# A graph network on one core: plain sums for two tiles in one product, and six instead of five or six gathered tiles a chunk

## The diff under test

- The plain sums of two neighbouring tiles are made in one product. Before, the product of a tile already took the rows of two tiles as its 32 stationary columns, with the windows of one; now it takes the windows of both, 12 columns instead of 6, for every second tile. Of the results, the rows of a tile with the windows of the same tile count. `slot_sums` then multiplies by the bias in two products, for even and odd tiles, with weights that have zeros for the other tile's rows.
- GpSimd's gathers are written out for all 58 chunks, with indices read straight from `gidx`. The copies of the indices by VectorE (`take_idx`) and their buffers are gone.
- Every chunk has six gathered tiles and eight picked ones. Sizes that follow from this (`PE_MAX`, `PAIRS`, the key rows and their transfers) become smaller.

```diff
-POOL_T = (6, 5)
+POOL_T = (6, 6)
 PE_MAX = CH - min(POOL_T)
 POOL_MAX = max(POOL_T)
 PAIRS = (PE_MAX + 1) // 2
...
-        xsrc_rows = [carve((CH + 1) * FEAT) for s in range(4)]
+        xsrc_rows = [carve(CH * FEAT) for s in range(4)]
...
-        idx = [carve(POOL_MAX).bitcast(i32) for s in range(4)]
...
-        b2_rows = sb("b2_rows", [P, HIDDEN])
+        b2_rows = sb("b2_rows", [P, 2, HIDDEN])
...
-                        def gather(c, s, r, n):
-                            pool.wait_ge(idx_ready, c + (1 + g * CHUNKS))
-                            if later(c, 4):
-                                pool.wait_ge(summed, c + (g * CHUNKS - 3))
+                        for c in range(CHUNKS):
+                            if c >= 4:
+                                pool.wait_ge(summed, c - 3 + g * CHUNKS)
                             pool.sem_inc(gather_turn, 1)
-                            for j in range(POOL_T[s]):
+                            for j in range(POOL_T[c % 2]):
+                                t = c * CH + j
                                 pool.indirect_dma_start(
-                                    out=xsrc[r][:, j, :], out_offset=None, in_=rows[ph],
-                                    in_offset=bass.IndirectOffsetOnAxis(ap=idx[r][:, j:j + 1], axis=0)
-                                ).then_inc(gathered[g][r], 16)
-                        steps(pool, gather)
+                                    out=xsrc[c % 4][:, j, :], out_offset=None, in_=rows[ph],
+                                    in_offset=bass.IndirectOffsetOnAxis(ap=gidx[:, t:t + 1], axis=0)
+                                ).then_inc(gathered[g][c % 4], 16)
...
-            def take_idx(g, c, r, n):
-                if later(c, 4):
-                    dve.wait_ge(gathered[g][r], (n - 1) * (16 * POOL_T[r % 2]))
-                nc.vector.tensor_copy(idx[r][:, 0:POOL_T[r % 2]], gidx[:, ds(c * CH, POOL_T[r % 2])]).then_inc(idx_ready, 1)
...
-                for j in range(CH):
-                    q, at = j % 4, TW + j * WIN
-                    last = mm(sum_bank[q * 32:(q + 1) * 32, at:at + WIN], xsrc_rows[r][:, j * FEAT:(j + 2) * FEAT],
-                              window[s][:, j * WIN:(j + 1) * WIN], start=True, stop=True, tile_position=(0, 32 * q))
+                for j in range(0, CH, 2):
+                    q, at = j // 2 % 4, TW + j * WIN
+                    last = mm(sum_bank[q * 32:(q + 1) * 32, at:at + 2 * WIN], xsrc_rows[r][:, j * FEAT:(j + 2) * FEAT],
+                              window[s][:, j * WIN:(j + 2) * WIN], start=True, stop=True, tile_position=(0, 32 * q))
                 last.then_inc(summed, 1)
...
-                mm(slot_bank[0:32, 0:SLOTS], b2_rows[:, :], sums_sb[s][:, TW:TW + SLOTS], start=False, stop=True,
-                   tile_position=(0, 0), skip_group_check=True).then_inc(slotted, 1)
+                to = slot_bank[0:32, 0:SLOTS].rearrange("p (j e n) -> p e j n", e=2, n=WIN)
+                plain = sums_sb[s][:, TW:TW + SLOTS].rearrange("p (j e n) -> p e j n", e=2, n=WIN)
+                for e in range(2):
+                    last = mm(to[:, e, :, :], b2_rows[:, e, :], plain[:, e, :, :], start=False, stop=True,
+                              tile_position=(0, 0), skip_group_check=True)
+                last.then_inc(slotted, 1)
...
-    b2_four = np.zeros((4, 32, 32), np.float32)
+    b2_four = np.zeros((4, 2, FEAT, 2, 32), np.float32)
...
-        b2_four[q, 0:FEAT, 0:FEAT] = flat("L1_gnn_fnet_b2", (FEAT, FEAT))
+        for e in range(2):
+            b2_four[q, e, :, e, 0:FEAT] = flat("L1_gnn_fnet_b2", (FEAT, FEAT))
```

More of the change, by code:

```diff
@@ L221, in gnn_kernel @@
         gates_kept = sem("gates_kept")
-        idx_ready = sem("idx_ready")
         gather_turn = sem("gather_turn")
@@ L319, in _ @@
                      (slot_matrix, slot_in), (turned[:, :], xg_in), (gw1_blocks, gw1_in), (keys[:, :], keys_in),
-                     (gw2_blocks[:, :], gw2_in), (b2_rows[:, :], b2_four), (w2q[:, :, :], w2_four), (fold[:, :], fold_in),
+                     (gw2_blocks[:, :], gw2_in), (b2_rows[:, :, :], b2_four), (w2q[:, :, :], w2_four), (fold[:, :], fold_in),
                      (wih[:, :], wih_t),
@@ L742, in widen @@
                     xwin[s].rearrange("p (j n i) -> p j n i", n=WIN, i=FEAT),
-                    xsrc[r][:, 0:CH, :].rearrange("p j (o i) -> p j o i", o=1).to_broadcast([P, CH, WIN, FEAT]),
+                    xsrc[r].rearrange("p j (o i) -> p j o i", o=1).to_broadcast([P, CH, WIN, FEAT]),
                     window_shows.rearrange("p (j n o) -> p j n o", n=WIN, o=1).to_broadcast([P, CH, WIN, FEAT]),
@@ L830, in step @@
                                 add_placed(g, c - 3, 1 - s, window_first(c - 3))
-                            if within(c, 3):
-                                take_idx(g, c + 3, (r + 3) % 4, n + (r + 3) // 4)
                             widen(g, c, s, r, n)
@@ L841, in _ @@
                         if g == 0:
[L842 to L845, removed]
                             make_low(0, 0)
@@ L857, in _ @@
                         if g == 0:
-                            for c in range(3):
-                                dve.wait_ge(gathered[0][c], SLOT_USES[c] * 16 * POOL_T[c % 2])
-                                take_idx(1, c, c, 1)
                             make_key_hot(1, 0, 0, 0, 1)
@@ L1208 @@
         "w2": flat("L1_gnn_fnet_w2", (HIDDEN, FEAT * FEAT)), "b2": flat("L1_gnn_fnet_b2", (1, FEAT * FEAT)),
-        "w2_four": w2_four.reshape(P, 4, HIDDEN), "b2_four": b2_four.reshape(P, 32), "fold": fold.reshape(P, FEAT),
+        "w2_four": w2_four.reshape(P, 4, HIDDEN), "b2_four": b2_four.reshape(P, 2, 32), "fold": fold.reshape(P, FEAT),
         "wih_t": turned("L1_gnn_gru_w_ih", (GATES, FEAT)), "whh": diagonal(turned("L1_gnn_gru_w_hh", (GATES, FEAT)), GROUP),
```

## The program it belongs to

```python
w = relu(edgefeats @ fnet_w1 + fnet_b1) @ fnet_w2 + fnet_b2     # 103125 x 256
W = w.reshape(-1, 16, 16)
inv_deg = 1.0 / max(segment_sum(ones, edge_dst), 1.0)
for _ in range(2):
    xj = hx[edge_src]                                   # the row of the source of every edge
    m = einsum('ei,eio->eo', xj, W)
    agg = segment_sum(m, edge_dst) * inv_deg[:, None]
    hx = _gru_cell(agg, hx, gru_w_ih, gru_w_hh, gru_b_ih, gru_b_hh)
```

## The kernel as it stood

| what | us |
|---|---|
| median of three runs | 1253.48 (1253.03 to 1255.92) |
| the profiled execution, its own time | 1254.72 |
| its span in the trace | 1252.9 |
| PE busy | 1083.1 (86%) |
| DVE busy | 1104.4 (88%) |
| POOL busy | 618.5 (49%) |
| ACT busy | 309.3 (25%) |
| first to last gather of the first GRU stage | 318.3 to 733.4 |
| first to last gather of the second GRU stage | 779.9 to 1197.2 |

### Profiler output for the unedited kernel

How to read it: one execution, slowest core, us unless ns; L and a number is a source line. 1 busy time by engine, 2 the same in 40 slices (tenths; PEclk the granted TensorE clock), 3 DMA queues, 4 the chain that set the end, 5 groups by cost and what they waited for, 6 DMA issues and landing times.

```text
span 1252.9 us, 66321 instructions
## 1 busy us (share of the span) xinstructions
PE 1083.1 (86%) x26578; PEld 970.2 (77%) x26579; DVE 1104.4 (88%) x2018; ACT 309.3 (25%) x878; POOL 618.5 (49%) x642
## 2 busy tenths in 40 slices
PE   1888888677799999999999986999999999999974
PEld 1656565466688899999989975888998988998873
DVE  8899999754899999999999984999999999999963
ACT  0677667500111111121112111111111111111111
POOL 0000000000677777777777730777777777777710
PEclk9898999877899999999999995999999999999985
DMA  2222222211233233223223311232223322333300
GB/s 67 77 91 88 91 91 90 94 37 63 57 78 74 71 78 81 71 73 83 73 71 79 80 38 49 60 79 76 71 72 82 76 71 71 86 72 71 78 7 7
DMA packets 74219, 88.51 MB, mean 71 GB/s; under 512 B 17639, under 2 KB 58656, under 8 KB 74144
## 3 DMA queue, kind: packets, MB, share of 16 engines
q1 hardware_dynamic: 53728, 82.13, 21.4%
q0 software_dynamic: 20416, 5.27, 4.8%
HBM read 72.73 MB, written 14.60 MB: 70 GB/s over the span
## 4 chain that ended last, share of the span: by engine, by line
PE 66%; issue 4%; DVE 3%; ACT 0%; DVEq 0%
PE psum L1018 40%; PE psum L1035 13%; PE psum L1040 4%; PE psum L1050 4%; PE psum L1155 2%; PE psum L1067 1%; PE psum L1060 1%; PE psum L1052 1%; DVE arena L741 1%; PE psum L945 0%; DVE arena L720 0%; DVE arena L715 0%; DVE arena L909 0%; DVEq L667 0%; PE psum L952 0%
## 5 line engine op out<-in xcount | busy, mean ns | idle before, releaser
L428 POOL DMA_INDIRECT arena<-table_dram,arena x638 | 618.2, 969 | 578.5 <-DVE arena L679 362.7
L1018 PE MATMUL psum<-rings,arena 128*128 128x208 bf16 (+1 forms) x5916 | 531.8, 250 | 11.1 <-DVE arena L687 5.8
L1018 PEld LDWEIGHTS psum<-rings,arena 128*128 128x128 bf16 x5916 | 504.5, 98 | 25.2 <-issue 12.8
L715 DVE TENSOR_TENSOR arena<-psum,arena 128x416 f32<-128x416 f32 x522 | 263.2, 558 | 26.1 <-PE psum L1018 21.8
L720 DVE TENSOR_REDUCE arena<-arena 128x128 f32<-128x1664 f32 x116 | 231.3, 1994 | 4.0
L1035 PE MATMUL psum<-arena 128*32 128x24 f32 x12992 | 171.4, 193 | 16.5 <-DVE arena L741 6.1
L741 DVE TENSOR_TENSOR arena<-arena,psum 128x1344 f32<-128x1344 f32 x116 | 179.0, 1543 | 4.9 <-ACT psum L472 2.5
L1035 PEld LDWEIGHTS psum<-arena 128*32 128x32 f32 x12992 | 144.3, 109 | 35.7 <-issue 26.4
L456 ACT ACTIVATE arena<-psum 128x416 f32 x272 | 146.9, 540 | 61.8 <-ACT arena L456 37.4
L490 ACT ACTIVATE arena<-psum 84x16 f32<-84x16 f32 x116 | 20.9, 181 | 448.6 <-PE psum L1060 448.6
L478 ACT ACTIVATE arena<-psum 128x420 f32<-128x420 f32 x116 | 60.5, 521 | 273.2 <-PE psum L1040 273.2
(11 more groups left out here) (152 smaller groups left out, 779.7 us busy)
## 6 DMA issues: line engine op xcount, KB each, us to landing
arena<-hidden_dram SPq DMA_DIRECT2D x116, 224.0 KB, 2.5
arena<-keys_dram SPq DMA_DIRECT2D x58, 288.0 KB
arena<-keys_dram SPq DMA_DIRECT2D x58, 256.0 KB
hidden_dram<-fresh SPq DMA_DIRECT2D x68, 192.0 KB, 1.9
arena<-table_dram,arena POOLq DMA_INDIRECT x638
edges_sb<-in_edge_t SPq DMA_DIRECT2D x68, 78.0 KB
table_dram<-rings SPq DMA_DIRECT2D x4, 200.0 KB, 1.9
fresh<-in_dst SPq DMA_DIRECT2D x1, 408.0 KB
```

What stands on the lines that cost most here:

```text
L428: pool.indirect_dma_start(out=xsrc[r][:, j, :], out_offset=None, in_=rows[ph], in_offset=bass.IndirectOffsetOnAxis(ap=idx[r][:, j:j + 1], ...
L715: nc.vector.tensor_tensor(picked[:, j:j + m, :, :], pick_bank[j // 2][:, 0:m * LOWS * FEAT].rearrange("p (j b f) -> p j f b", j=m, f=FEAT) ...
L1018: last = mm(pick_bank[j // 2][:, at:at + (t1 - t0) * FEAT], key_hot[s][:, a * EC + j * P:a * EC + (j + 1) * P], parts[:, k, t0:t1, :], sta ...
```

## Timing with the edit

Change in run time: +0.87%.

The changed kernel takes 1267.54 us (median of six runs, 1266.43 to 1270.62). Against the kernel before, run beside it, the ratio is 1.0087, with a 95% interval from 1.006 to 1.0114: slower by 0.9%. Measured a second time it was 1.0097 (1.007 to 1.0124). The kernel before, beside it, took 1257.76 us (median of six runs, 1253.03 to 1260.13), so the medians are 9.8 us apart. The span of the profiled execution is 1266.9 us, 14.0 us more than before; the profiled execution of the kernel before, at 1254.72 us, is one of its faster ones.

The account below looks back on a forecast made before the run. GpSimd's six gathers a chunk, 7.58 to 7.63 us, were taken to bound both GRU stages. The first adds 4 to 6 us, the second 6 to 9, in all 10 to 15 more: 1263 us, range 1248 to 1274.

Parts of the forecast that it names:

- The pace of the gathers: GpSimd in both GRU stages: six gathers take 7.58 to 7.63 us a chunk, 440 to 442 us a stage.
- Writing the gathers out does not shorten them: GpSimd: 0.30 us stands before every gather, with fixed addresses and in the loop alike; unrolling does not remove it.
- They start earlier in the first stage: First GRU stage: gathers may start 10 us earlier, at 308.5, as no index copy holds them.
- What the other engines save turns into waiting: GRU stages: TensorE and VectorE would come to 6.8 us a chunk or little above, but wait for GpSimd.
- picking products: TensorE: 348 picking products fewer, 31 us by their share of 531.8 us in 5916.
- short sums: TensorE: half of 72.9 us of short plain sums saved, perhaps 25 us counting, less two added bias products.
- The sum: First stage ends 4 to 6 us later, the second adds 6 to 9 us; in all 10 to 15 us more.
- The way to the other side: Gathers without index waits keep 0.94 + 0.30 us, 433 us a stage: about 1249 us; faster by over 0.3% given 0.17.

## Looking back

### Why the prediction was right

The prediction gave 1263 us, slower, in a range of 1248 to 1274 us; measured were 1267.5 us, and a ratio of 1.0087 to the kernel before. The forecast started from 1253.5 us for the kernel before, which took 1257.8 us when it ran beside the changed one: a rise of 9.5 us was forecast, and the medians differ by 9.8 us.

The main cause: with six gathered tiles in every chunk, instead of six and five in turn, GpSimd's gathers became the bound of both GRU stages. Each takes 0.96 us with 0.30 us in front of it, so 348 of them fill 441 us of each stage without a break, where the kernel before had 319 in 415 to 417 us, with some waits. Put into the kernel before by itself, the sixth gather made it 1.8% slower (1280.9 us); taken back from the changed kernel, it left a gain of 1.7% (1236.6 us). The rest of the change is no part of the loss.

Step by step:

- *The pace of the gathers.* The prediction took six gathers of 1.263 to 1.271 us, start to start, 440 to 442 us a stage. The trace has 1.269 and 1.267 us, 441.3 and 440.7 us. The forecast came from adding the idle time in front of each gather, put down to issue, to its busy time. By busy time alone, six gathers of 0.97 us are 5.8 us, and an engine at 53% of the span looks idle.
- *Writing the gathers out does not shorten them.* The 0.30 us stood before gathers with fixed addresses and before those in the loop alike, and stands before those that are written out.
- *They start earlier in the first stage.* Forecast was 308.5 us; it was 310.1, against 318.3 before. In the kernel before with six gathers in every chunk the first still came at 320.6 us. This shift of about 10 us fits the step from 1.018 of that kernel to 1.012 of the one that also has the gathers written out; the two were measured on different chips and their intervals overlap, so its size in time is not shown. In the traces of these two the second stage begins at 799.3 and 789.2 us. With six and five gathers in turn and two-tile products, gathers that are written out and start at 308.9 us gave 1236.6 us, and gathers in the loop that start at 320.3 us gave 1233.6 us: there the earlier start brought nothing that can be measured.
- *What the other engines save turns into waiting.* With the sixth gather left out (its rows zero) and all else kept, the kernel took 1207.5 us, and a chunk 6.97 and 6.86 us. So the other engines could have run at that pace; held to GpSimd's they wait. The prediction had 6.8 us or little above: close in the second stage, which hangs on TensorE, and short by 0.17 us in the first, where VectorE is full. That could be read before: in the kernel before VectorE was busy 295.4 of the 300 us from 400 to 700, and the forecast took its numbers from the second stage. TensorE's saving was too large as well: 31 us were counted for picking products and some 25 us for short sums, and its busy time fell by 37.4 us, that of the picking products by 20.8 us (531.8 to 511.0). These mis-sized terms did no harm, as GpSimd's was larger. The two-tile products save TensorE about 0.3 us a chunk. Where GpSimd is the bound they moved the time from 1272.9 to 1269.3 us only, within the noise; put into the kernel before, whose chain of waits lay on TensorE, they took 1.9% off (1233.6 us).
- *The sum.* Forecast were 4 to 6 us more in the first stage and 6 to 9 in the second. In the traces the second stage's first gather comes 7.0 us later, a little outside: the gathers began 1.6 us later than forecast, and the last window sums started 6.0 us after the last gather, where 3.5 us had been put. In the second stage they started 4.8 us after it. The span grew by 14.0 us in all, so 7.0 us came after the second stage's first gather. Of the forecast 10 to 15 us the spans give the upper part and the medians, 9.8 us apart, fall just short of its lower edge; the spans are of one execution each.
- *The way to the other side*, gathers of 0.94 + 0.30 us and a time of 1249 us, did not come. The mean gather stayed at 0.96 us, because 70 of the 696 still take over 1.0 us; they make up 12.7 of the 16.3 us by which all gathers exceed 0.94 us each.

The Trainium skill, DMA: Bandwidth & Descriptors, section "SWDGE vs HWDGE vs iDMA", says that for a DMA issued from GpSimd a core of that engine computes the descriptors in software. The trace of the changed kernel agrees in that each gather of 128 rows holds POOL for 0.94 us or more, though the packets of its queue take only 5.2% of the span of the 16 DMA engines; what POOL does in the 0.94 us the trace does not show.

### What to carry to other kernels

When work can go to either of two engines, compare their paces with the time between instructions counted in: 0.30 us of issue on each 0.96 us gather was the difference between an engine with a quarter of its time free and one that was full. At 5.5 gathers a chunk GpSimd was already level with TensorE once the two-tile products were in: in the second stage of that kernel no gather waited over 0.32 us. Six a chunk passed the balance point, and the price took all that the products had won and more. When a change has several parts, time each alone: here the two-tile products were worth 1.9%, and the sixth gather of every second chunk cost about 2.6 points (ratios of 0.983 without and 1.009 with it).

### What the runs showed of the hardware

Most gathers take 0.94 to 0.95 us, but some take 1.0 to 1.3 us, and one in each stage of the changed kernel 1.5 and 1.9 us. Two rows of the changed kernel from the same time, of POOL and of DVE:

```profile
999.93 1.15 POOL L426 DMA_INDIRECT arena<-table_dram,gidx  x1 [0.30 <-issue]
```

```profile
999.78 0.88 DVE L679 TENSOR_SCALAR arena<-arena,keys 128x1024 bf16<-128x1024 f16 x2
```

From 850 to 1150 us there are 20 gathers of over 1.0 us in the changed kernel, 23 in the kernel before and 25 in the one with five gathers; every one of them overlaps VectorE's one-hot comparison of the keys (a TENSOR_SCALAR from f16 to bf16 in SBUF, 0.5 us). None of these 68 overlaps the evictions of picked rows from PSUM (L707, in the kernel before L715), which about half of the shorter gathers do. But an overlap with the comparison does not always go with a longer gather: 31 short ones of the changed kernel overlap one as well. The Trainium skill, SBUF — State Buffer, section "Who interferes with whom", says that a VectorE `tensor_scalar` in a two-port mode and GpSimd exclude each other at a shared pair of SBUF ports. The overlap agrees with it in kind; the measured delay, mostly 0.1 to 0.2 us, is less than a whole comparison. In the first stage the comparison does not account for all of them: of the 67 gathers of over 1.0 us from 400 to 700 us in the kernel with five gathers, 30 overlap it, and the other 37 overlap two small one-hot builds (L685 and L691, 0.25 and 0.23 us) that VectorE makes in the first stage alone, and evictions beside them. Of the 147 shorter ones 5 overlap L685. No run here moved the comparison or these builds away from the gathers, so neither is shown as the cause. In all it is small: the time of the changed kernel's gathers over 0.94 us each adds up to 8.4 and 7.8 us a stage.
